# Attention of a vision tower: ScalarE's order on the way in, and half of the causal mask moved from TensorE to VectorE

**Trace summary.** How to read it: one execution, slowest core, us unless ns; L and a number is a source line. 1 busy time by engine, 2 the same in 40 slices (tenths; PEclk the granted TensorE clock), 3 DMA queues, 4 the chain that set the end, 5 groups by cost and what they waited for, 6 DMA issues and landing times.

```text
span 314.5 us, 5915 instructions
## 1 busy us (share of the span) xinstructions
PE 296.2 (94%) x1788; PEld 253.0 (80%) x1788; DVE 179.3 (57%) x509; ACT 147.5 (47%) x362; POOL 144.7 (46%) x161
## 2 busy tenths in 40 slices
PE   4999999988899999999998999999999999999894
PEld 4887655576799999777887889889998999989683
DVE  0148466786366779889795588676212232222476
ACT  0111356775445642754356844424343555553283
POOL 3002283707637467681013368677761555423261
PEclk9999999999789999999999999999999999999999
DMA  7573525587599676197315566455451466660753
GB/s 229 194 266 134 201 92 150 155 194 205 111 200 216 156 145 172 46 392 273 127 14 171 174 195 181 122 123 179 128 191 44 160 200 202 196 190 34 216 175 97
DMA packets 41091, 52.31 MB, mean 166 GB/s; under 512 B 20606, under 2 KB 33340, under 8 KB 40806
## 3 DMA queue, kind: packets, MB, share of 16 engines
q1 hardware_dynamic: 34518, 40.21, 44.5%
q0 software_dynamic: 2400, 6.56, 6.8%
q10 hardware_dynamic: 4144, 5.18, 4.8%
HBM read 40.86 MB, written 11.07 MB: 165 GB/s over the span
## 4 chain that ended last, share of the span: by engine, by line
PE 78%; DVE 9%; DMA 5%; ACT 3%; issue 2%; POOL 1%; DVEq 0%; ACTq 0%; SPq 0%
PE banks L1631 12%; PE banks L1640 12%; PE banks L1544 11%; PE banks L1343 8%; PE banks L1445 5%; PE banks L1471 5%; PE banks L1388 5%; PE banks L1487 3%; PE banks L1393 2%; DVE h_sb L1331 2%; PE banks L1537 2%; PE banks L1458 2%; PE banks L1618 2%; PE banks L1367 2%; DMA qn_sb<-z_rows,gidx_sb 1%
## 5 line engine op out<-in xcount | busy, mean ns | idle before, releaser
L1631 PE MATMUL banks<-qn_sb,w_sb 128*128 128x128 f32 x400 | 49.0, 276 | 0.4 <-issue 0.3
L1631 PEld LDWEIGHTS banks<-qn_sb,w_sb 128*128 128x128 f32 x400 | 46.7, 192 | 1.0 <-issue 1.0
L1640 PE MATMUL banks<-w_sb,sq_sb 128*128 x200 | 47.1, 379 | 0.0
L549 POOL DMA_INDIRECT y_rows<-pT_sb,sidx_sb x25 | 24.8, 992 | 42.6 <-DVE pT_sb L1264 42.0
L543 POOL DMA_INDIRECT qn_sb<-z_rows,gidx_sb x25 | 26.7, 1068 | 36.0 <-DVE gidx_sb L1166 20.6
L730 ACT ACTIVATE qn_sb<-banks,col_sb 128x128 f32<-128x128 f32 x50 | 20.1, 454 | 43.9 <-PE banks L1618 43.9
L1640 PEld LDWEIGHTS banks<-w_sb,sq_sb 128*128 128x128 f32 x200 | 36.7, 190 | 4.3
L1264 DVE TENSOR_TENSOR pT_sb<-banks,p_sb 128x256 f32<-128x256 f32 x25 | 10.6, 424 | 48.4 <-PE banks L1640 45.6
L741 ACT ACTIVATE sq_sb<-banks,col_sb 128x128 f32<-128x128 f32 x100 | 31.2, 364 | 13.5 <-PE banks L1631 13.5
L1343 PE MATMUL banks<-patch_sb,wtok_sb 128*128 128x252 f32 (+1 forms) x120 | 27.1, 391 | 4.1 <-DMA wtok_sb<-in_w_tok 4.1
L1343 PEld LDWEIGHTS banks<-patch_sb,wtok_sb 128*128 128x128 f32 x120 | 23.5, 214 | 6.6 <-DMA wtok_sb<-in_w_tok 4.1
(11 more groups left out here) (246 smaller groups left out, 593.6 us busy)
## 6 DMA issues: line engine op xcount, KB each, us to landing
w_sb<-in_w SPq DMA_DIRECT2D x25, 512.0 KB, 3.9
w_sb<-in_w SPq DMA_DIRECT2D x1, 4096.0 KB, 12.6
qk_rows<-patch_sb ACTq DMA_DIRECT2D x11, 342.0 KB, 4.9
vrep_sb<-v_rows SPq DMA_DIRECT2D x15, 216.0 KB
kc_sb<-qk_rows SPq DMA_DIRECT2D x33, 76.0 KB, 3.4
patch_sb<-in_patches SPq DMA_DIRECT2D x3, 756.0 KB, 4.7
qk_sb<-y_rows SPq DMA_DIRECT2D x10, 224.0 KB, 4.6
v_rows<-v_sb SPq DMA_DIRECT2D x11, 114.0 KB
```

The source lines that it names most:

```text
L549: pool.indirect_dma_start(out=y_dram, out_offset=bass.IndirectOffsetOnAxis(ap=sidx_sb[:, j:j + 1], axis=0), in_=ys_sb[:, s * D:(s + 1) * D ...
L1631: last = nc.tensor.matmul(bank[2 + 2 * s + c // 2][:, (c % 2) * 128:(c % 2 + 1) * 128], w1_sb[:, w0:w0 + 128], xsT_sb[:, (2 * s + k) * 128 ...
L1640: last = nc.tensor.matmul(bank[6 + s][:, 0:D], hidT_sb[:, s * HID + k * 128:s * HID + (k + 1) * 128], w2_sb[:, ds(e * 4 * D + k * D, D)], ...
```

**Starting point.**

| | before |
|---|---|
| time, median of 3 | 317.14 us (317.05 to 318.14) |
| the profiled execution: time, span | 316.48 us, 314.5 us |
| TensorE busy | 296.2 us, 94% of the span |
| VectorE busy | 179.3 us, 57% |
| ScalarE busy | 147.5 us, 47% |
| GpSimd busy | 144.7 us, 46% |
| mean granted TensorE clock | 0.988 |
| last q and k tiles made, attention steps | about 54 to 129 us of the span |

**Computes.**

```python
h = h + attn(_layernorm(h))

def attn(x):
    q, k, v = x @ Wq.T, x @ Wk.T, x @ Wv.T      # 16 heads of 16 channels
    q = _layernorm(q, gq, bq)                   # over the 16 channels of a head
    k = _layernorm(k, gk, bk)
    scores = einsum('nhld,nhmd->nhlm', q, k)
    scores = where(causal, scores, -1e30)
    p = softmax(scores, axis=-1)
    return einsum('nhlm,nhmd->nhld', p, v) @ Wo.T + bo
```

**Change tried.** On ScalarE, keep_qk(3) moves from ahead of the last qkv_step to behind it, and keep_qk(5) from the end of attention step 0 to step 1, behind keep_pT(1). The mask of heads 0 to 7 (`hf == 0`) is no longer put into the bank by TensorE: the first product opens the bank, and VectorE adds the mask in the bank ahead of the maximum. The mask of heads 8 to 15 stays with TensorE. The dummy matmul moves from behind the scores of tile 1 to ahead of the attention steps.

```diff
@@ ScalarE: attn_step(t, s) @@
                 keep_pT(t)
+                if t == 1:
+                    keep_qk(5)
                 if ahead(t, 1):
                     exp_half(t + 1, 1 - s, 0)
                     exp_half(t + 1, 1 - s, 1)
...
                 if t == 0:
                     keep_qk(4)
-                if ahead(t, 5):
+                elif ahead(t, 5):
                     keep_qk(t + 5)
@@ ScalarE: the way in @@
             for t in range(NT):
                 if t in (6, 7):
                     keep_qk(t - 6)
-                if t in (9, 10):
-                    keep_qk(t - 7)
+                if t == 9:
+                    keep_qk(2)
                 qkv_step(t, t % 2)
...
+            keep_qk(3)
             root(2)
@@ VectorE @@
+            mask8 = con_sb[0:T, K_MASK:K_MASK + SEQ].unsqueeze(1).broadcast_to([T, NH // 2, SEQ])
+
             def shift(t, s):
...
                     dve.wait_ge(scored, 2 * t + hf + 1)
+                    if hf == 0:
+                        nc.vector.tensor_tensor(sc, sc, mask8, ALU.add).then_inc(max_set, 1)
+                        dve.wait_ge(max_set, 3 * t + 1)
                     nc.vector.tensor_reduce(mx, sc, AX.X, ALU.max).then_inc(max_set, 1)
-                    dve.wait_ge(max_set, 2 * t + hf + 1)
+                    dve.wait_ge(max_set, 3 * t + hf + 2)
@@ TensorE: scores(t, halves) @@
                     pe.wait_ge(shifted_cr, 2 * t + hf + 1)
-                    nc.tensor.matmul(bank[5 - hf][0:T, 0:CH // 2], idb_sb[0:T, :], mask8, start=True, stop=False, skip_group_check=True)
+                    if hf == 1:
+                        nc.tensor.matmul(bank[5 - hf][0:T, 0:CH // 2], idb_sb[0:T, :], mask8, start=True, stop=False, skip_group_check=True)
                     for n in range(4):
...
                         last = nc.tensor.matmul(bank[5 - hf][0:T, n * 2 * SEQ:(n + 1) * 2 * SEQ], qd_sb[0:96, q0:q0 + T],
-                                                kc_sb[0:96, k0:k0 + 2 * SEQ], start=False, stop=True, skip_group_check=True)
+                                                kc_sb[0:96, k0:k0 + 2 * SEQ], start=(hf == 0), stop=True, skip_group_check=True)
@@ TensorE: attn_step(t, s), and ahead of the steps @@
                 if ahead(t, 1):
                     scores(t + 1)
-                if t == 0:
-                    busy(1)
...
             pe.wait_ge(v_kept_cr, NT + 2)
+            busy(1)
             attn_tiles(attn_step)
```

**Outcome.** Run time went down by 0.96%.

| | before | after |
|---|---|---|
| time, median of 19 | 317.14 us (315.71 to 321.72) | 313.69 us (311.39 to 316.70) |
| after : before, 95% interval | | 0.9904 (0.9882 to 0.9926) |
| the profiled execution: time, span | 316.48, 314.5 us | 315.75, 313.9 us |
| TensorE busy | 296.2 us | 295.2 us |
| VectorE busy | 179.3 us | 183.2 us |

The kernel became about 3 us faster; the comparison leaves disturbed executions out. The execution that was profiled is one of the longer ones of the changed kernel.

The account below looks back on a forecast made before the run. TensorE was taken to set the pace. Gains of 1.45 us (wait), 2.8 us (step 2) and 1.4 us (mask) sum to 5.6 us; less 1.6 us for the transfer leaves 4.0 us: 313.1 us, between 311.2 and 315.9.

Parts of the forecast that it names:

- The order in step 1: ScalarE, attention step 1: keep_qk(5) behind keep_pT(1) removes 1.45 us of TensorE's wait; step 2 gives back 2.8 us if the clock holds.
- the shorter wait: TensorE ahead of the value matmuls of step 1: of 2.05 us some 0.6 us stay, so 1.45 us go.
- step 2 at full clock: Attention step 2, 8.39 us at the lowered clock against 5.57 us for step 3: 2.8 us back if the clock holds.
- The transfers: Store and load of q and k for step 4: data lands around 87 to 88 us, wanted at 86; 1.6 us taken off.
- a new fall of the clock: Rival: new waits at the entry and step 4 lower the clock for longer than one step, 319 us; slower had chance 0.06.
- VectorE's add at no cost: VectorE in the attention steps: the add replacing mask matmuls takes about 0.47 us, fits its idle time, so costs nothing.
- The entry at nothing: Entry to the attention steps: moving keep_qk(3) delays the first exponentials about as much as the moved dummy matmul hid: nothing.
- The mask's 1.4 us: TensorE in the attention steps: eleven mask matmuls at 0.13 us each leave it, 1.4 us gained.
- The path: Chain that ended last, kernel before: through TensorE's matmuls in all eleven attention steps but for one place.

**Why the prediction was right in the time and wrong in the price of the loads.**

The prediction was 313.1 us, between 311.2 and 315.9; 313.69 us was measured, 0.9904 of the time before (0.9882 to 0.9926).

**Main cause.** TensorE spends less time at its lower clock, and that is most of the gain. In executions timed side by side the mean granted clock rose from 0.982 to 0.989. One minus this clock, times the span, is an estimate of the time lost to the lower level: 5.8 us before (22 executions), 3.3 us after (6), so 2.5 of some 3.4 us. The rest, 0.9 us, has the size of what the missing mask matmuls give on the chain that ended last: 0.13 us for each of six tiles from the last wait for a load on, 0.78 us.

Where the clock was kept up is shown for one place, the entry to the attention steps. The dummy matmul ahead of the steps stands in TensorE's wait for VectorE's first tile. In six profiles with it there, the clock stayed at 1.00 at the entry, and the values of step 0 came 4.75 to 5.14 us behind the start of the last scores of tile 0. In four of five profiles without it, the clock fell to between 0.50 and 0.59 behind a wait of 0.89 to 1.56 us, and this took 7.26 to 7.82 us; the fifth, the profile before, shows no fall and 5.85 us. The falls came with the mask on either engine.

Which edit brings how much is not settled. Each part taken back by itself left about half of the gain or more: 0.9948 of the time before (0.9912 to 0.9984) without the dummy matmul's new place, 0.9915 (0.9869 to 0.9961) with the whole mask on TensorE, 0.9886 (0.9825 to 0.9946) with ScalarE's order in step 1 as before, against 0.9893 (0.9842 to 0.9944) for the full change. Nor do the parts add: the dummy matmul alone gave nothing (1.0004, 0.9960 to 1.0049), and the order alone 0.9955 (0.9917 to 0.9993). The move of keep_qk(3) was never undone alone. Two kernels that differ in it only, both with the dummy matmul in its old place, came to 0.9948 and 0.9954 of the time before, but by the medians of all executions to 0.992 and 0.999, so a share for it isn't excluded.

**The order in step 1: seen rightly, and worth little beside the rest.** The prediction gave 1.45 us for the shorter wait and 2.8 us for step 2 at full clock. Both happened in the trace: the wait went from 2.05 to 0.54 us, the clock stayed at 1.00 from 82 to 86 us where it had been 0.50, and the values of step 2 started 5.33 us earlier. But taking the order back cost nothing by the ratios (0.9886 against 0.9893) and 0.95 us by the medians, within the noise.

**The transfers: named, and sized too small.** The prediction took 1.6 us off for a wait ahead of the scores of tile 4. This is the term that failed. That wait itself came a little shorter, 1.16 us, for a load that landed at 87.3 us as foreseen. What the sum left out is a second wait of 1.16 us, for tile 5, and the clock behind the first one (0.64, then 0.50, between 88 and 92 us), an estimated 1.7 us more. Together that is about the 4.1 us of its lead which the changed kernel lost between steps 2 and 5. Without the loads of q and k of these two tiles the kernel took 0.9776 of the time before (0.9695 to 0.9856), again about 4 us less. The prediction did name a new fall of the clock, but only as a rival, at 319 us, and not in its sum.

A wait for a load did not always bring a fall: none came behind the second wait of 1.16 us, none behind three of 1.18, 0.56 and 1.52 us with the mask back, and none behind 1.97 us for tile 3 with the loads of tiles 4 and 5 left out.

The Trainium skill, page "TensorE: Matmul & The Clock Gate", section "Loop structure matters more than you think", says that whether matmuls stay at full clock is set by the loop nest, and shows a long wait for DMA between every matmul as the bad form. The trace agrees in part: 1.00 ahead of the first wait of 1.16 us and 0.50 from 90 to 92 us behind it, but 1.00 behind the other waits just named.

**VectorE's add at no cost: right inside the steps, wrong at the entry.** The add took 0.48 us where 0.47 us was foreseen, and in the later steps TensorE never waited for it. At the entry it lengthens the wait for VectorE from about 0.9 us to between 1.18 and 1.56 us; with the dummy matmul in it 0.28 us are left.

**The entry at nothing: wrong.** The prediction set the later exponentials against the moved dummy matmul. In the trace the value matmuls of step 0 started at 72.60 us instead of 73.29. With the mask moved and the entry as before they started at 74.94 us.

**The mask's 1.4 us: right for a step, too large for the sum.** Each later step was 0.13 us shorter (5.44 us instead of 5.57, and 5.05 instead of 5.18 farther on). But the prediction counted eleven of them, and those ahead of the load of tile 5 only lengthen TensorE's waits: only the six from tile 5 on shorten the chain that ended last. By the time it is 0.7 us (0.9915 with the mask back, against 0.9893) to 1.7 us (the medians), so the size is not confirmed.

**The path.** The prediction had the chain leave TensorE at one place in the attention steps of the kernel before. It left it in step 0 and step 10 too, for ScalarE's copies of 0.56 us (72.60 us) and 0.37 us (128.95 us); neither changes the sum.

**Why the sum came out close.** That is partly luck. The loads and the clock behind them were taken 2.5 us too small, and the mask was counted in full where about half of it shortens the chain. Against that stands the entry, put at nothing, where the kernels with the dummy matmul in its old place mostly show a fall of the clock.

**To carry to other kernels.**

Before counting a removed wait as time won, find the next transfer that the engine will reach and when its data lands: a faster step ends there, and the clock that was saved in one step can be lost in the next. When work moves from a full engine to one with idle time, check the first tile by itself, where nothing yet overlaps the longer chain; here the clock stayed at 1.00 at the entry in every profile with a dummy matmul in that place. Parts of one change should be taken back one at a time, because the part with the largest effect in the trace may add nothing to the time that can be measured. And read the clock over many executions: one profile shows where it fell that time, and not how often it falls there.

**What was not expected of the hardware.**

The same wait of 2.05 us in step 1 let the clock fall behind it in the kernel before, with the mask alone moved, and with the dummy matmul alone moved (0.50 from 82 to 84 us), but not in the profiled execution of the changed kernel with keep_qk(5) put back (1.00 from 82 to 86 us). At the entry a wait of 1.18 us was enough for a fall to 0.50, and one of 0.89 us for a fall to 0.56; a wait of 1.97 us for a load brought none. So the length of one wait alone does not tell whether the clock falls.

The last load of k for tile 5 took 7.65 us from issue to landing, where the median of these loads in the kernel before was 3.4 us; the DMA share was 1.09 to 1.13 from 88 to 92 us. For this load an estimate from the median would be too early by more than 4 us.
